# A Mamba block with an FP4 feed-forward on eight cores: feed-forward rounding, turns and output moved between groups, exponentials and copies alternated, last products added in pairs

## The chip, the cores and the metric

The kernel runs on the 8 cores of one Trainium2 chip. Each core takes 2 of the 16 sequences (256 tokens each, so 512 tokens) with all weights repeated, and no core talks to another. A core has four engines with an instruction stream each: PE (TensorE), DVE (VectorE), ACT (ScalarE) and POOL (GpSimd), and a fifth stream, SP, that issues DMAs. A stream runs strictly in the order in which it is written; streams meet only in semaphores. The metric is the device time of the slowest core, in microseconds (us), as the median of several runs.

## The reference

```python
xn = _layernorm(x, axis=-1)
x = x + mamba(xn, ...) + ffn(xn, ...)

# mamba: 128 model channels, 256 inner channels, 16 states
x_in, z = split(xn @ in_proj_w.T)
x_in = silu(causal_conv(x_in, 4 taps) + conv_b)
dbc = x_in @ x_proj_w.T                 # delta_in, B (16), C (16)
delta = softplus(delta_in @ dt_proj_w.T + dt_proj_b)
for every token:                        # h: 256 channels x 16 states
    h = exp(delta * A) * h + delta * B * x_in
    y = sum_over_states(h * C) + D * x_in
return (y * silu(z)) @ out_proj_w.T

# ffn: 352 hidden channels; every operand is rounded to FP4 (E2M1) in blocks of 16
h = silu(q(xn) @ q(w_gate).T) * (q(xn) @ q(w_up).T)
return q(h) @ q(w_down).T
def q(x):                               # blocks of 16 along the last dimension
    scale = max(max(abs(x)) / 6, 1e-12)
    return round_to_grid(x / scale) * scale
```

## The kernel before

Everything is float32. Channels lie on the 128 partitions, so the 256 inner channels make two halves, and the 512 tokens lie along the free dimension. The 16 states are worked on four at a time. That makes 8 groups n = 0 to 7: groups 0 to 3 are the four sets of states of half 0, groups 4 to 7 those of half 1. In a group there are four scans, j = 0 to 3, one state each. Scan (n, j) goes through these stations:

- ACT writes exp(delta * A) into one of two PSUM banks, `dA_ps[j % 2]` (`expo(n, j)`, L331). Since there are two banks, it has to wait until the scan two places earlier is over (L329).
- POOL makes the input term `dbx` for two states at once (`times_b(n)`, L681, 128x1024, two per group).
- DVE runs the recurrence in one scan instruction over 512 tokens into `hs` (L560).

Once all four scans of group n are over, PE, ACT and PE again reduce over the states:

- PE transposes the states in four quarters q (`turn_states(n, q)`, L715) into the two PSUM banks `turn_ps[q % 2]`.
- ACT copies each quarter to SBUF (`move_turned(n, q)`, L338). A bank is filled again once its copy is over.
- PE multiplies with C and adds over states (`sum_states(n)`, L740). In PE's stream `sum_states(n - 1)` stands between quarters 1 and 2 of group n.

So work on group n's states runs on PE and ACT while DVE scans group n + 1. Group 7 is not turned: its four products with C are formed elementwise in `prod` (POOL j = 0, 1 at L698, DVE j = 2, 3 at L573), which needs C times silu(z) first (POOL, L694).

Beside this main line runs the feed-forward's second rounding, of the hidden values `hid`. DVE takes block maxima (L590, in two halves) and makes scales (L620 to L624); POOL multiplies by the reciprocals (`by_rcp`, L226, 128x1408); DVE does `exponent` (L227), `step_up` (L233) and `step_off` (L234); POOL multiplies by the scales (`by_scale`, L236). Then PE transposes the result in three chunks (`turn_hq(c)`, L746), ACT copies each (`move_hq(c)`, L420), and PE multiplies with the weights (`out_ffn`, L870). For half 0, `start_y` (L730) puts D * x_in into the sum, and after group 3 the sum is copied (`move_yT(0)`, L426), turned back (`turn_y`, L883), gated on DVE (`gate_0`, L583) and projected (`out_mamba`, L875). `start_y(1)` does the first of these for half 1.

What sets the order around the change is the hand-written place of each call in its engine's stream. In ACT's stream of group n the order is two exponentials, two copies of quarters of group n - 1, two exponentials, two copies. The copies of the feed-forward stand in groups 5 and 6:

```python
                if n == 5:
                    move_hq(0)
                if n == 6:
                    move_hq(2)
                expo(n, 2)
                if n == 5:
                    move_yT(0)
                    move_hq(1)
```

At the end, PE adds the two POOL products into `y_ps[0]` by two identity matmuls (`join_product`, L890), adds the turned sum of half 1 (`join_y`, L895), projects DVE's two products separately (L875, 4 tiles each) and last the gated sum; DVE adds the result to `x_sb` (L634) and SP stores it.

## Time and profile before

| | us |
|---|---|
| median of the runs (3 runs, 95.09 to 95.32) | 95.27 |
| the profiled execution, its own time | 95.46 |
| its span (slowest core, first to last instruction) | 93.7 |
| spans of the eight cores | 92.0 to 93.7 |
| busy in the span: PE, DVE, POOL, ACT | 76.0, 69.8, 61.3, 60.0 |
| 32 scans on DVE | 37.1 |
| DVE idle ahead of scans, waiting for exponentials | 5.2 |

The profile is of one execution, on its slowest core, core 1. Busy time is summed over each engine's instructions, so it says where work is and not what the end waits for. For that, read the timeline of one engine at a time: a row gives the start, the length and, in brackets, how long the engine sat idle before it and on whose result. A row with x2 or x4 holds several instructions in a chain. 1.8 us of the execution's time (95.46 less 93.7) lie outside the span. In the profile, PE's granted clock is 1.00 at 2.4 GHz and 0.50 at 1.2 GHz.

### The profile page before, as it was taken

Reading aid. Unit: us, or ns where it says so; the run is one execution under the profiler, and the core shown is the slowest. Engines: PE = TensorE matmul, PEld = TensorE weight load, DVE = VectorE, ACT = ScalarE, POOL = GpSimd, SP = SyncE. Lnnn points to the kernel's source line nnn. Section 1 sums busy time; section 2 is a strip of 40 time slices with the busy share of each in tenths; the row PEclk is TensorE's granted clock in tenths of the full one; section 3 lists DMA queues with packets and bytes.
Section 4 is the critical chain, followed back from the end, with each engine's and each line's share of the span. In section 5 each row is a group of like instructions: output and inputs, shape, how many; then the busy total and the mean of one; then the engine's idle time right before and its main releaser. Section 6 shows DMA issues by size and latency. Waiting matters only on the chain.

```text
span 93.7 us, 1528 instructions; the slowest of 8 cores (92.0 to 93.7 us)
## 1 busy us (share of the span) xinstructions
PE 76.0 (81%) x583; PEld 52.2 (56%) x583; DVE 69.8 (75%) x93; ACT 60.0 (64%) x105; POOL 61.3 (65%) x38
## 2 busy tenths in 40 slices
PE   3962999999699998983693892699997899987960
PEld 2231966431235444762672681668985799754950
DVE  0078546997795996799999999998648999368330
ACT  5012734979907999988668775666699996194000
POOL 6600044419799693699999999999999991900000
PEclk9999999999999999999669569555999999999998
DMA  1999910000118649989970006500000000000003
GB/s 35 272 205 249 404 42 0 0 0 0 28 42 201 217 63 173 367 243 248 413 296 4 7 0 234 213 0 0 7 0 0 0 0 7 0 0 0 0 0 112
DMA packets 6258, 9.56 MB, mean 102 GB/s; under 512 B 1510, under 2 KB 4556, under 8 KB 6124
## 3 DMA queue, kind: packets, MB, share of 16 engines
q1 hardware_dynamic: 5980, 9.22, 32.5%
q10 hardware_dynamic: 272, 0.26, 0.9%
q8 instruction: 4, 0.07, 0.3%
q14 instruction: 2, 0.02, 0.0%
HBM read 8.07 MB, written 1.41 MB: 101 GB/s over the span
## 4 chain that ended last, share of the span: by engine, by line
PE 44%; DVE 20%; ACT 20%; DMA 7%; issue 5%; SPq 1%; DVEq 0%
DVE hs L560 13%; PE misc_ps L752 10%; PE turn_ps L715 8%; DMA conv_col<-in_L_attn_conv_w 7%; PE y_ps L740 5%; ACT dA_ps L331 4%; ACT hT L338 3%; PE misc_ps L875 3%; PE dA_ps L768 3%; PE misc_ps L870 3%; DVE misc_ps L590 2%; DVE fp_quotients L233 2%; DVE fp_steps L227 2%; PE y_ps L746 1%; ACT L408 1%
## 5 line engine op out<-in xcount | busy, mean ns | idle before, releaser
L560 DVE TENSOR_TENSOR_SCAN hs<-dA_ps,dbx 128x512 f32<-128x512 f32 x32 | 37.1, 1205 | 5.2 <-ACT dA_ps L331 5.2
L681 POOL TENSOR_TENSOR dbx<-u,b_rows 128x1024 f32<-128x1024 f32 x14 | 36.4, 2623 | 3.3 <-DMA b_rows<-bc_rows_dram 3.3
L715 PE MATMUL turn_ps<-ident,hs 128*128 128x128 f32 x112 | 19.5, 327 | 8.3 <-DVE hs L560 7.6
L331 ACT ACTIVATE dA_ps<-dt,A_col 128x510 f32<-128x510 f32 x32 | 21.8, 699 | 4.5 <-DVE hs L560 4.5
L715 PEld LDWEIGHTS turn_ps<-ident,hs 128*128 128x128 f32 x112 | 16.3, 202 | 11.5 <-DVE hs L560 8.5
L338 ACT COPY hT<-turn_ps 128x512 f32<-128x512 f32 x28 | 15.6, 596 | 6.5 <-PE turn_ps L715 6.5
L740 PE MATMUL y_ps<-hT,c_diag 128*32 128x128 f32 x224 | 9.8, 329 | 0.7 <-ACT hT L338 0.7
L740 PEld LDWEIGHTS y_ps<-hT,c_diag 128*32 128x32 f32 x224 | 7.6, 153 | 2.5 <-ACT hT L338 1.2
L226 POOL TENSOR_TENSOR fp_quotients<-fp_values,ffn_scale 128x1120 f32<-128x1120 f32 x1 | 2.1, 2097 | 9.2 <-DVE ffn_scale L224 9.2
L758 PE MATMUL misc_ps<-ident 128*128 128x512 f32 x4 | 3.8, 1101 | 1.5 <-POOL ident L642 1.5
L469 DVE BATCH_NORM_STATS2 stats<-x_sb 128x6 f32<-128x128 f32 x4 | 0.9, 280 | 4.9 <-DMA x_sb<-in_L_attn_x 4.9
L698 POOL TENSOR_TENSOR dbx<-hs,b_rows 128x512 f32<-128x512 f32 x2 | 2.5, 1285 | 2.1 <-DVE hs L560 2.1
L230 POOL TENSOR_TENSOR qx<-qx,qx_step 128x512 f32<-128x512 f32 x1 | 2.3, 2276 | 2.3 <-DVE qx_step L229 2.3
L752 PE MATMUL misc_ps<-xnT,inT 128*128 128x512 f32 x6 | 3.7, 711 | 0.0
L752 PE MATMUL misc_ps<-xnT,convT 128*128 128x512 f32 x8 | 3.6, 592 | 0.0
L768 PE MATMUL dA_ps<-dtwT,xp_nat 128*128 128x256 f32 x8 | 3.4, 568 | 0.0
L343 ACT ACTIVATE rstd<-meanvar 128x4 f32<-128x4 f32 x1 | 0.2, 206 | 4.2 <-DVE meanvar L472 4.2
L870 PE MATMUL misc_ps<-downT,hqT 128*128 128x128 f32 (+1 forms) x24 | 2.8, 274 | 0.0
L236 POOL TENSOR_TENSOR fp_quotients<-fp_quotients,ffn_scale 128x384 f32<-128x384 f32 (+1 forms) x3 | 2.4, 822 | 0.6 <-DVE fp_quotients L231 0.5
L870 PEld LDWEIGHTS misc_ps<-downT,hqT 128*128 128x128 f32 (+1 forms) x24 | 2.8, 191 | 0.0
L227 DVE TENSOR_SCALAR fp_steps<-fp_quotients 128x1120 int32<-128x1120 int32 (+1 forms) x2 | 2.6, 1322 | 0.0
L758 PEld LDWEIGHTS misc_ps<-ident 128*128 128x128 f32 x4 | 1.2, 323 | 2.6 <-POOL ident L642 1.5
(147 smaller groups left out, 134.2 us busy)
## 6 DMA issues: line engine op xcount, KB each, us to landing
b_rows<-bc_rows_dram SPq DMA_DIRECT2D x10, 512.0 KB, 8.0
c_diag_dram<-c_diag SPq DMA_DIRECT2D x1, 1024.0 KB, 5.7
c_diag<-c_diag_dram SPq DMA_DIRECT2D x2, 512.0 KB, 11.7
x_sb<-in_L_attn_x SPq DMA_DIRECT2D x1, 256.0 KB, 4.1
dtw_nat<-in_L_attn_dt_proj_w ACTq DMA_DIRECT2D x1, 256.0 KB, 3.9
xp_nat<-in_L_attn_x_proj_w SPq DMA_DIRECT2D x1, 256.0 KB, 4.9
in_nat<-in_L_attn_in_proj_w SPq DMA_DIRECT2D x1, 256.0 KB, 4.5
out<-x_sb SPq DMA_DIRECT2D x2, 128.0 KB, 2.1
```

What stands on the lines that cost most here:

```text
L227: exponent = lambda eng, q, stp: eng.tensor_scalar(stp.bitcast(I32), q.bitcast(I32), EXP_BITS, STEP_BITS, ALU.bitwise_and, ALU.bitwise_or)
L331: act.activation(cols(dA_ps[j % 2][:, :]), cols(dt[:, half, :]), ACT.Exp, scale=A_col[:, half, s:s + 1]).then_inc(exp_done, 1)
L338: act.copy(hT[:, n % 2, 4 * q:4 * q + 4, :].rearrange("p o d -> p (o d)"), turn_ps[q % 2][:, :]).then_inc(hT_moved, 1)
L560: dve.tensor_tensor_scan(out=hs[n % 3][:, TOK * j:TOK * j + TOK], data0=dA_ps[j % 2][:, :], data1=dbx[n % 3][:, j, :], initial=0.0, op0=AL ...
L681: pool.tensor_tensor(dbx[n % 3][:, 2 * p:2 * p + 2, :], u[:, half, :].unsqueeze(1).broadcast_to([P, 2, TOK]), b_rows[:, SG * sg + 2 * p:SG ...
L715: last = pe.transpose(turn_ps[q % 2][:, o * P:o * P + P], cols[:, 4 * q + o, :], ident[:, :])
L740: last = pe.matmul(y, lhsT=by_off(c_diag[:, sg, :])[:, off, :], rhs=hT[:, n % 2, off, :], start=False, stop=(n in (NSG - 1, STEPS - 2) and ...
L752: last = pe.matmul(ps, lhsT=l, rhs=r, start=(k == 0), stop=(k == len(lhs) - 1))
L758: pe.matmul(misc_ps[0][:, :], lhsT=ident[:, :], rhs=ident[:, :].unsqueeze(1).broadcast_to([P, TILES, P]), start=True, stop=True)
L768: return pe.matmul(dA_ps[0][:, DI * kb:DI * kb + DI], lhsT=xp_nat[:, c, kb * P:kb * P + P], rhs=dtwT[:, c, :], start=(c == 0), stop=(c == 1))
L870: pe.matmul(out_bank(t), lhsT=hqT[0:w, c, tok[t]], rhs=downT[0:w, c, :], start=(t % 2 == 0 and c == 0), stop=False, skip_group_check=True)
L875: last = pe.matmul(out_bank(t), lhsT=lhs[:, tok[t]], rhs=w, start=False, stop=stop, skip_group_check=True)
```

## The change

All of it moves calls in the streams, apart from the end, where products are added in pairs.

- **ACT.** Group n (1 to 7) now alternates: exponential 0, copy of quarter 3 of group n - 2, exponential 1, quarter 0 of group n - 1, exponential 2, quarter 1, exponential 3, quarter 2. The copies of the rounded hidden values stand one group earlier: chunk 0 ahead of exponential 2 of group 4, chunk 1 ahead of exponential 3 of group 4, chunk 2 ahead of exponential 2 of group 5. The copy of half 0's sum stands ahead of exponential 3 of group 5.
- **DVE.** Both block maxima follow the hidden product at the end of group 0, the scales come in the middle of group 1, `exponent` in the middle of group 2, `step_up` at its end, `step_off` in the middle of group 3.
- **POOL.** `by_rcp` comes after group 2's `dbx` instead of group 3's, `by_scale` after group 4's instead of group 5's. At the end POOL adds its two products into one.
- **PE.** `start_y(1)` moves from group 3 to group 1. `turn_hq` of chunks 0 and 1 goes ahead of quarters 2 and 3 of group 3, chunk 2 ahead of quarters 2 and 3 of group 4. Half of `out_ffn` moves to group 4. `sum_states(5)` goes behind two quarters of group 6. There is one `join_product` instead of two.
- **The end.** DVE adds its two products, one sequence after the other, and PE projects the sum: 4 tiles instead of 8.

```diff
--- ACT
-            for n in range(STEPS - 1):
+            for n in range(1, STEPS):
                 expo(n, 0)
+                if n >= 2:
+                    move_turned(n - 2, 3)
                 expo(n, 1)
...
-                    move_turned(n - 1, 0)
-                    move_turned(n - 1, 1)
+                move_turned(n - 1, 0)
+                if n == 4:
+                    move_hq(0)
                 if n == 5:
-                    move_hq(0)
-                if n == 6:
                     move_hq(2)
                 expo(n, 2)
+                move_turned(n - 1, 1)
+                if n == 4:
+                    move_hq(1)
                 if n == 5:
                     move_yT(0)
-                    move_hq(1)
                 expo(n, 3)
...
-                    move_turned(n - 1, 2)
-                    move_turned(n - 1, 3)
...
+                move_turned(n - 1, 2)
             move_turned(STEPS - 2, 3)
             move_yT(1)
--- DVE
-                    if n == 1 and j % 2 == 1:
-                        largest_hid(j // 2)
-                    if n == 2 and j == 3:
+                    if n == 1 and j == 1:
...
+                    if n == 2 and j == 1:
                         dve.wait_ge(qh_p, 1)
                         exponent(dve, *H_[2:]).then_inc(qh_v, 1)
-                    if n == 3 and j == 1:
+                    if n == 2 and j == 3:
                         dve.wait_ge(qh_v, 6)
                         step_up(dve, *H_[2:]).then_inc(qh_v, 1)
-                    if n == 3 and j == 3:
+                    if n == 3 and j == 1:
                         dve.wait_ge(qh_v, 7)
                         step_off(dve, *H_[2:]).then_inc(qh_v, 1)
...
+                if n == 0:
+                    largest_hid(0)
+                    largest_hid(1)
...
             times_c(2)
             times_c(3)
+            dve.wait_ge(multiplied, 2)
+            for b in range(SEQS):
+                dve.tensor_tensor(prod[:, 2, seq[b]], prod[:, 2, seq[b]], prod[:, 3, seq[b]], ALU.add).then_inc(multiplied, 1)
             dve.wait_ge(y_joined, 1)
--- POOL
                 times_b(n)
-                if n == 3:
+                if n == 2:
                     pool.wait_ge(qh_v, 5)
                     by_rcp(pool, *H_[0:3]).then_inc(qh_p, 1)
-                if n == 5:
+                if n == 4:
                     pool.wait_ge(qh_v, 8)
                     by_scale(pool, H_[0], H_[2]).then_inc(qh_p, 1)
...
+            pool.wait_ge(multiplied_p, 2)
+            pool.tensor_tensor(prod[:, 0, :], prod[:, 0, :], prod[:, 1, :], ALU.add).then_inc(multiplied_p, 1)
--- PE
-                if n == 6:
-                    sum_states(n - 1)
                 turn_states(n, 0)
                 turn_states(n, 1)
-                if 0 < n < 6:
+                if n > 0:
                     sum_states(n - 1)
+                if n == 3:
+                    turn_hq(0)
+                    turn_hq(1)
+                if n == 4:
+                    turn_hq(2)
                 turn_states(n, 2)
-                if n == 6:
-                    join_product(0)
                 turn_states(n, 3)
...
-                if n == 3:
+                if n == 1:
                     start_y(1)
-                    turn_hq(0)
-                    turn_hq(1)
                 if n == 4:
                     turn_y()
-                    turn_hq(2)
+                    out_ffn((0, 1))
                 if n == 5:
-                    out_ffn((0, 1))
                     out_ffn((2, 3))
...
-            join_product(1)
+            join_product()
             join_y()
-            for j in range(2):
-                pe.wait_ge(multiplied, j + 1)
-                out_mamba(prod[:, 2 + j, :], woT[:, 1, :], range(TILES))
+            for b in range(SEQS):
+                pe.wait_ge(multiplied, b + 3)
+                out_mamba(prod[:, 2, :], woT[:, 1, :], (2 * b, 2 * b + 1))
```

The compiled streams show where the moved calls end up. First ACT, from the last exponential of group 4 to the third of group 6, in the kernel before. L331 writes exponentials into `dA_ps`, L338 copies quarters of states, L420 copies a chunk of the rounded hidden values and L426 the sum of half 0.

```order
L331 ACTIVATE dA_ps<-dt,A_col 128x2x255 x2
L338 COPY hT<-turn_ps 128x512 x2
L420 COPY hqT<-misc_ps 128x512
L331 ACTIVATE dA_ps<-dt,A_col 128x2x255
L426 COPY yT<-y_ps 128x512
L420 COPY hqT<-misc_ps 128x512
L331 ACTIVATE dA_ps<-dt,A_col 128x2x255
L338 COPY hT<-turn_ps 128x512 x2
L331 ACTIVATE dA_ps<-dt,A_col 128x2x255 x2
L338 COPY hT<-turn_ps 128x512 x2
L420 COPY hqT<-misc_ps 96x512
L331 ACTIVATE dA_ps<-dt,A_col 128x2x255 x2
```

The same engine in the changed kernel, groups 4 and 5, beginning with exponential 1 of group 4 and the copy of quarter 0 of group 3.

```order
L331 ACTIVATE dA_ps<-dt,A_col 128x2x255
L338 COPY hT<-turn_ps 128x512
L420 COPY hqT<-misc_ps 128x512
L331 ACTIVATE dA_ps<-dt,A_col 128x2x255
L338 COPY hT<-turn_ps 128x512
L420 COPY hqT<-misc_ps 128x512
L331 ACTIVATE dA_ps<-dt,A_col 128x2x255
```

The first two chunk copies moved from group 5 to group 4, and each stands directly ahead of an exponential of group 4.

On PE, the kernel before has this from quarters 0 and 1 of group 3 on (L715 turns states, L740 sums, L730 is `start_y(1)`, L746 turns the hidden values):

```order
L715 MATMUL turn_ps<-ident,hs 128x128 x16
L740 MATMUL y_ps<-hT,c_diag 32x128 x16
L715 MATMUL turn_ps<-ident,hs 128x128 x8
L730 MATMUL y_ps<-D_diag,x_in 32x128 x16
L746 MATMUL misc_ps<-ident,fp_quotients 128x128 x8
L715 MATMUL turn_ps<-ident,hs 128x128 x8
L740 MATMUL y_ps<-hT,c_diag 32x128 x16
L715 MATMUL turn_ps<-ident,hs 128x128 x8
L883 MATMUL y_ps<-ident,yT 128x4x32 x4
L746 MATMUL misc_ps<-ident,fp_quotients 96x128 x4
```

The changed kernel has this from the same place on (its L716, L741, L747, L884 and L871 are the L715, L740, L746, L883 and L870 of before):

```order
L716 MATMUL turn_ps<-ident,hs 128x128 x16
L741 MATMUL y_ps<-hT,c_diag 32x128 x16
L747 MATMUL misc_ps<-ident,fp_quotients 128x128 x8
L716 MATMUL turn_ps<-ident,hs 128x128 x16
L741 MATMUL y_ps<-hT,c_diag 32x128 x16
L747 MATMUL misc_ps<-ident,fp_quotients 96x128 x4
L716 MATMUL turn_ps<-ident,hs 128x128 x8
L884 MATMUL y_ps<-ident,yT 128x4x32 x4
L871 MATMUL misc_ps<-downT,hqT 128x128 x6
```

The hidden values are turned in the middle of a group's turning now, behind the sum, where they stood at its end before.

## Rows read from the trace of the kernel before

**Rows 1.** Spans of the cores and their mean granted clock: the slowest core.

```profile
core 1: 93.7 us, clock 0.923
```

**Rows 2.** Waits, longest first: engine and line, waited for, total us, times, longest.

```profile
DVE hs L560 <- ACT dA_ps L331: 5.2, 5, 2.3
```

**Rows 3.** Timeline of DVE: start, us, instruction, count, idle before it and releaser.

```profile
39.95 2.33 DVE L560 TENSOR_TENSOR_SCAN hs<-dA_ps,dbx 128x512 f32<-128x512 f32 x2
42.20 0.87 DVE L590 TENSOR_REDUCE misc_ps<-fp_values 128x44 f32<-128x704 f32 x1
...
46.12 0.25 DVE L620 TENSOR_SCALAR qh_scale<-misc_ps 128x88 f32<-128x88 f32 x1
...
51.79 1.52 DVE L227 TENSOR_SCALAR fp_steps<-fp_quotients 128x1408 int32<-128x1408 int32 x1
...
56.99 2.32 DVE L560 TENSOR_TENSOR_SCAN hs<-dA_ps,dbx 128x512 f32<-128x512 f32 x2
59.24 1.59 DVE L234 SCALAR_TENSOR_TENSOR fp_quotients<-fp_steps,fp_quotients 128x1408 f32<-128x1408 f32 x1
60.76 4.55 DVE L560 TENSOR_TENSOR_SCAN hs<-dA_ps,dbx 128x512 f32<-128x512 f32 x4
66.37 2.34 DVE L560 TENSOR_TENSOR_SCAN hs<-dA_ps,dbx 128x512 f32<-128x512 f32 x2 [1.06 <-ACT dA_ps L331]
70.05 1.23 DVE L560 TENSOR_TENSOR_SCAN hs<-dA_ps,dbx 128x512 f32<-128x512 f32 x1 [1.34 <-ACT dA_ps L331]
...
82.73 2.34 DVE L560 TENSOR_TENSOR_SCAN hs<-dA_ps,dbx 128x512 f32<-128x512 f32 x2 [2.29 <-ACT dA_ps L331]
```

**Rows 4.** Timeline of ACT: copies and exponentials in groups 4 and 7.

```profile
60.53 0.59 ACT L338 COPY hT<-turn_ps 128x512 f32<-128x512 f32 x1 [0.49 <-PE turn_ps L715]
...
81.52 0.59 ACT L338 COPY hT<-turn_ps 128x512 f32<-128x512 f32 x1 [2.58 <-PE turn_ps L715]
82.00 0.70 ACT L331 ACTIVATE dA_ps<-dt,A_col 128x510 f32<-128x510 f32 x1
82.62 0.59 ACT L338 COPY hT<-turn_ps 128x512 f32<-128x512 f32 x1
```

**Rows 5.** Timeline of PE: group 3's and group 5's turning, at the two clocks.

```profile
59.37 1.97 PE L715 MATMUL turn_ps<-ident,hs 128*128 128x128 f32 x8 [2.67 <-DVE hs L560]
61.27 1.94 PE L740 MATMUL y_ps<-hT,c_diag 128*32 128x128 f32 x32
...
72.91 1.17 PE L715 MATMUL turn_ps<-ident,hs 128*128 128x128 f32 x8 [0.74 <-DVE hs L560]
74.01 1.11 PE L740 MATMUL y_ps<-hT,c_diag 128*32 128x128 f32 x32
```

**Rows 6.** Stretches: us, busy PE, PEld, DVE, ACT, POOL (instructions), PE clock, DMA.

```profile
50.00:51.90 1.90, 0.00 (x1) 0.00 (x0) 1.90 (x3) 1.90 (x4) 1.90 (x2) 0.99 0.00 0
51.90:55.20 3.30, 3.27 (x36) 2.84 (x40) 3.30 (x3) 2.51 (x5) 3.30 (x2) 0.50 0.02 5
57.00:58.60 1.60, 0.00 (x0) 0.00 (x0) 1.60 (x3) 0.66 (x2) 1.60 (x1) 1.00 0.71 271
58.70:65.50 6.80, 6.13 (x59) 4.95 (x63) 6.61 (x6) 4.47 (x8) 6.80 (x3) 0.50 0.16 65
```

**Rows 7.** Timeline of POOL.

```profile
47.65 2.60 POOL L226 TENSOR_TENSOR fp_quotients<-fp_values,qh_scale 128x1408 f32<-128x1408 f32 x1
50.21 12.87 POOL L681 TENSOR_TENSOR dbx<-u,b_rows 128x1024 f32<-128x1024 f32 x4
63.04 2.59 POOL L236 TENSOR_TENSOR fp_quotients<-fp_quotients,qh_scale 128x1408 f32<-128x1408 f32 x1
65.59 9.43 POOL L681 TENSOR_TENSOR dbx<-u,b_rows 128x1024 f32<-128x1024 f32 x4
```

**Rows 8.** Timeline of PE and DVE at the end.

```profile
87.75 1.95 PE L875 MATMUL misc_ps<-small_T,dbx 128*128 128x128 f32 x16
...
90.18 0.87 DVE L634 TENSOR_TENSOR x_sb<-misc_ps,x_sb 128x256 f32<-128x256 f32 x2 [1.48 <-PE misc_ps L875]
```

More of the change, by code:

```diff
@@ L426, in move_yT @@
                 act.copy(yT[:, :], y_ps[half][:, :]).then_inc(yT_moved, 1)
-            for n in range(STEPS - 1):
+            expo(0, 0)
+            expo(0, 1)
+            move_gate_up(0)
+            move_gate_up(1)
+            expo(0, 2)
+            expo(0, 3)
+            softplus_1()
+            move_down_xq()
+            silus()
+            for n in range(1, STEPS):
                 expo(n, 0)
+                if n >= 2:
+                    move_turned(n - 2, 3)
                 expo(n, 1)
-                if n == 0:
-                    move_gate_up(0)
-                    move_gate_up(1)
-                else:
-                    move_turned(n - 1, 0)
-                    move_turned(n - 1, 1)
+                move_turned(n - 1, 0)
+                if n == 4:
+                    move_hq(0)
                 if n == 5:
-                    move_hq(0)
-                if n == 6:
                     move_hq(2)
                 expo(n, 2)
+                move_turned(n - 1, 1)
+                if n == 4:
+                    move_hq(1)
                 if n == 5:
                     move_yT(0)
-                    move_hq(1)
                 expo(n, 3)
-                if n == 0:
-                    softplus_1()
-                    move_down_xq()
-                    silus()
-                else:
-                    move_turned(n - 1, 2)
-                    move_turned(n - 1, 3)
-            expo(STEPS - 1, 0)
-            expo(STEPS - 1, 1)
-            move_turned(STEPS - 2, 0)
-            expo(STEPS - 1, 2)
-            move_turned(STEPS - 2, 1)
-            expo(STEPS - 1, 3)
-            move_turned(STEPS - 2, 2)
+                move_turned(n - 1, 2)
             move_turned(STEPS - 2, 3)
@@ L601, in _ @@
                         gate_0()
-                    if n == 1 and j % 2 == 1:
-                        largest_hid(j // 2)
-                    if n == 2 and j == 3:
+                    if n == 1 and j == 1:
+                        dve.wait_ge(qh_v, 2)
+                        dve.tensor_scalar(qh_scale[:, 1, :], qh_max, 1.0 / 6.0, 1e-12, ALU.mult, ALU.max).then_inc(qh_v, 1)
+                        dve.wait_ge(qh_v, 3)
+                        dve.reciprocal(qh_rcp, qh_scale[:, 1, :]).then_inc(qh_v, 1)
+                        dve.wait_ge(qh_v, 4)
+                        dve.tensor_scalar(qh_scale[:, 2, :], qh_rcp, -SHRINK, None, ALU.mult).then_inc(qh_v, 1)
+                    if n == 2 and j == 1:
                         dve.wait_ge(qh_p, 1)
                         exponent(dve, *H_[2:]).then_inc(qh_v, 1)
-                    if n == 3 and j == 1:
+                    if n == 2 and j == 3:
                         dve.wait_ge(qh_v, 6)
                         step_up(dve, *H_[2:]).then_inc(qh_v, 1)
-                    if n == 3 and j == 3:
+                    if n == 3 and j == 1:
                         dve.wait_ge(qh_v, 7)
@@ L885, in turn_y, with join_product @@
                 last.then_inc(made["y"], 1)
-            def join_product(j):
-                pe.wait_ge(multiplied_p, j + 1)
-                pe.matmul(y_ps[0][:, :], lhsT=ident[:, :], rhs=prod[:, j, :], start=(j == 0), stop=False, skip_group_check=True)
+            def join_product():
+                pe.wait_ge(multiplied_p, 3)
+                pe.matmul(y_ps[0][:, :], lhsT=ident[:, :], rhs=prod[:, 0, :], start=True, stop=False, skip_group_check=True)
             def join_y():
```

7 lines of the change are left out of this document (removed).

## The prediction, made before the changed kernel ran

> **What bounds the kernel now.** First the spans of the cores: the slowest, core 1, has 93.7 us [rows 1], inside an execution of 95.46 us. That execution is 0.19 above the median of 95.27, so a change of the span is put on 95.27. Then the waits: DVE's scans waited 5.2 us for exponentials [rows 2], five times. The timeline of DVE says where. Up to the start of group 4 at 60.76 DVE has no idle time (from 39.95 on), because the rounding of the hidden values sits between its scans. From there on it idles: 1.06 ahead of group 5, 1.34 ahead of scan (5, 2), 2.29 ahead of (7, 2) [rows 3], and two short ones. Scans without a gap follow each other every (4.55 - 1.2) / 3 = 1.12 us [rows 3]. So the kernel has two stretches: up to 60.76 DVE's own work is the limit, after it the ring scan, turning on PE, copy on ACT, exponential on ACT, next scan.
>
> PE's price in this ring depends on its clock. Two quarters of turning take 1.90 from start to the next group at 1.2 GHz (59.37 to 61.27) and 1.10 at 2.4 GHz (72.91 to 74.01); a sum takes 1.94 and 1.11 [rows 5]. The clock was 0.50 in 51.9 to 55.2 and in 58.7 to 65.5, after stretches of nearly 2 us in which PE did nothing (50.0 to 51.9, 57.0 to 58.6) [rows 6]. From the end of turning one quarter, ACT's copy starts 1.16 after the turning began at the low clock (60.53 against 59.37, [rows 4, 5]); for the high one I take 0.75. On ACT a copy holds the stream for 0.48 and an exponential for 0.62 (81.52, 82.00, 82.62 [rows 4]); a scan can start some 0.73 after the start of its exponential (82.73 against 82.00, [rows 3, 4]).
>
> **Part 1: rounding moved forward, DVE.** The same instructions run between 39.95 and group 4, in another order, so DVE arrives there at the same time to within a few tenths. Two things move inside. The scales are ready after two maxima (0.8 each), two scans (2.24) and the three small steps (1.2, as from 46.12 to the next scan [rows 3]): 39.95 + 0.1 + 1.6 + 2.24 + 1.2 = 45.1 instead of 47.4. And `step_off` no longer stands behind the last scan of group 3: that scan now ends not at 56.99 + 2.32 = 59.3 but 1.3 later, about 60.6, when group 4 begins. PE starts on group 3's states that much later.
>
> How DVE and POOL get in each other's way: `exponent` took 1.52 at 51.79 [rows 3], and the four `dbx` products beside the three rounding steps took 12.87, against 9.43 for four without them [rows 7]: POOL lost 3.4 us. By the Trainium skill ("SBUF — State Buffer", Who interferes with whom) a DVE instruction with two SBUF inputs or in a two-port mode and a GpSimd instruction that reads SBUF shut each other out for a whole instruction; the trace agrees, and by that rule moving the rounding to other places could cost DVE up to one POOL product, 2.36, at each of three steps. The sum takes no such cost: both engines' rounds are unchanged in length (two scans 2.24, one product 9.43 / 4 = 2.36), so the steps meet a product's end as they do now; up to 1 us on top is in the range.
>
> **Part 2: POOL, and when the rounded values exist.** `by_rcp` starts at 45.2, POOL having waited for the scales, and takes 2.60. Four products of groups 3 and 4 with their stalls take 12.87: 45.2 + 2.6 + 12.9 = 60.7. Then `by_scale`, 2.59 [rows 7]: the values exist at 63.3. Before it was 63.04 + 2.59 = 65.63. So the early rounding gains only 2.3 us there, but the copy that needs it moves forward by a whole group.
>
> **Part 3: ACT waits for the turned hidden values, group 4.** The changed stream of ACT has `move_hq(0)` directly ahead of exponential (4, 2). It needs `turn_hq(0)` on PE, and that stands behind quarters 0 and 1 of group 3 and `sum_states(2)`, and needs `by_scale`. PE has then been idle for some 2 to 3 us, so the low clock applies: 60.65 + 1.90 + 1.88 = 64.4, copy at 64.4 + 1.16 = 65.6, exponential (4, 2) at 66.1, its scan at 66.85. Before, (4, 2) started at 60.76 + 2.24 = 63.0. Behind it the same happens in small: exponential, copy of quarter 1, `move_hq(1)` (0.5), exponential: scan (4, 3) at 66.1 + 0.62 + 0.48 + 0.5 + 0.73 = 68.45, ending at 69.65. Group 5 can begin at once (69.6), where it began at 66.37 [rows 3]: **+3.2 us**; the old gap of 1.06 ahead of it is gone, since only quarter 2 stands ahead of its exponential now.
>
> **Part 4: the same in group 5.** `move_hq(2)` stands ahead of exponential (5, 2) and needs, from 69.65 on, two quarters, `sum_states(3)` and the turning of chunk 2. All low: 0.05 + 1.90 + 1.88 + 1.1 = 4.9; all high: 0.05 + 1.1 + 1.05 + 0.7 = 2.9. PE idles from about 68 to 69.65, so it begins low; in 51.9 to 55.2 the clock came back after 3.3 us of work [rows 6], which would fall near the end of the sum. I take 4.3. Then the copy 0.5 and 0.73 to the scan: (5, 2) at 69.65 + 5.5 = 75.2. Before 70.05 [rows 3]: **+5.1**.
>
> **Part 5: groups 5 to 7 behind that.** From scan (5, 2) the stream is walked on at the high clock: (5, 3) 1.6 later (two copies between exponentials), the gating 0.6, four scans of group 6 without a gap (the early half of `out_ffn` delays group 5's turning by 0.7, which the slack of two scans covers), then (7, 2) is late by 0.95, because group 6's quarter 0 stands behind the rest of `out_ffn` and `out_mamba` on PE. Scans end 13.3 after (5, 2) starts. Before, it was 82.73 + 2.34 - 70.05 = 15.0. So 1.7 comes back, most of it from the old gap of 2.29: scans end at 88.5 instead of 85.07, **+3.4**. Moving `sum_states(5)` and `start_y(1)` is in this walk at no cost; the latter runs at 52 to 54, and quarter 0 of group 2 has to wait for it about 1 us, covered by DVE's rounding steps behind which exponential (3, 2) has 1.7 to spare.
>
> **Part 6: the end.** The eight tiles of products (1.95 for 16 passes [rows 8]) become four: -0.97. The pair add on DVE (two of 128x256; no row shows them, the nearest are the two adds into `x_sb`, 0.87 for both [rows 8]) runs while PE still joins, when DVE has nothing else to do; POOL's add (half a 1024-wide product, 1.2) starts after scan (7, 1) and is ready before PE has finished `sum_states(6)`. Without that cover each would cost its own length. One join less falls in an old gap. **-0.9**.
>
> Sum: 3.4 - 0.9 = +2.5, so 95.27 + 2.5 = 97.8.
>
> **The rivals.**
> A. *The clock is high in group 5 but low in group 4.* Then Part 4 gives 2.9 instead of 4.3: 96.4. For it: the clock stayed at 1.00 through several short pauses of PE.
> B. *The clock stays high through groups 4 and 5.* `by_scale` at 63.3 is then the later condition: copy at 64.0, scan (4, 2) at 65.25, group 5 at 68.0, scan (5, 2) at 72.2, scans end at 85.5; +0.4 - 0.9 = -0.5: 94.8, a little faster. For it: `start_y(1)` gives PE work in an early pause. Against it: by the walk PE has nothing to do from about 57.5 to 60.6. By the Trainium skill ("TensorE: Matmul & The Clock Gate", Part 1) the throttled clock is the default and activity releases it, which speaks against B as the rows do.
> C. *The chunk copies do not hold ACT, and POOL becomes the bound.* Then the gaps of 5.2 go, and `dbx` paces the scans: 63.3 + 6 x 2.36 = 77.4 for the last pair, scans end at 79.8, but then come C times silu(z), two half-wide products and the add on POOL, 2.36 + 2.36 + 1.2, and DVE's products get in their way for 1: POOL's sum is there at 84.3. Before, PE could not join until the last states were summed, 0.9 after the last scan's end at 85.07, so this is 1.7 earlier, and with the 0.9 of the end 2.6: 92.7, faster. It needs the hidden values turned by 61.6, 1.7 before they exist. Against it: nothing in the trace makes POOL that much quicker.
> D. *The pair adds and the spreading do not help at the end*, or the clock falls again in groups 6 and 7, where one sum and two quarters cost 1.6 more: 99.4.
>
> **How the numbers follow.** Forecast 0.50, A 0.18, B 0.15, C 0.09, D 0.08. Around the forecast itself 97.0 to 98.7 (where the clock comes back in either group, and a DVE step held by POOL). To leave out no more than 2 in 10, without C and D, the range is 94.5 to 98.9. A measurement tells about 0.3% (0.29 us) from no change: B splits into 0.10 faster, 0.04 same, 0.01 slower; with C that makes faster 0.19, same 0.05, slower 0.76.
>
> **What would show it.** Right: in the changed kernel ACT waits for the turning of the hidden values ahead of two L420 copies, near 61.9 to 65.6 and near 71 to 74; DVE idles ahead of scans (4, 2) and (5, 2) by 3 to 4 us each, and not ahead of (5, 0); group 4 begins near 60.6; the end from the last scan is 0.9 shorter. Wrong: these copies find their values ready (C), or PE's clock is 1.00 at 61 to 64 (B), or DVE's step instructions take over 2.5 us each (POOL in the way).

## The result, and the profile after

| | us | of the kernel before |
|---|---|---|
| kernel before, median of 4 | 95.29 | |
| changed kernel, median of 4 (101.05, 99.63, 106.57, 99.11) | 100.34 | 1.0435 [1.0363, 1.0507] |
| changed kernel again (x8), median of 4 | 98.53 | 1.0270 [1.0220, 1.0319] |
| changed kernel a third time (x11), median of 6 | 98.52 | 1.0232 [1.0147, 1.0317] |

The change makes the kernel slower. In two of the first four executions, 101.05 (the profiled one) and 106.57, some cores held a lower clock all along; here and below, ratios leave such executions out, while medians take all. The cores of the 101.05:

```profile
core 0: 99.0 us, clock 0.814
core 1: 99.0 us, clock 0.802
...
core 3: 94.3 us, clock 0.928
core 4: 97.9 us, clock 0.818
core 5: 98.4 us, clock 0.804
...
core 7: 95.8 us, clock 0.875
```

Cores 0, 1, 4 and 5 are not to be compared with [rows 1]. So the same kernel is read in the profiled execution of x8, 98.72 us, whose cores lie between 95.2 and 96.7 us. Its slowest core is core 0:

```profile
core 0: 96.7 us, clock 0.859
...
core 6: 95.2 us, clock 0.928
```

The waits, as in [rows 2], longest first (engine and line, waited for, total us, times, longest):

```profile
DVE hs L555 <- ACT dA_ps L331: 9.0, 5, 4.0
...
ACT hqT L420 <- PE misc_ps L747: 6.3, 2, 3.2
```

Scans waited 5.2 us for exponentials before and wait 9.0 now. The copies of the turned hidden values, L420, had no such wait and now have two, 6.3 us together. The timeline of DVE shows where, against [rows 3] (start, us, instruction, count, idle before it and releaser):

```profile
49.85 1.36 DVE L227 TENSOR_SCALAR fp_steps<-fp_quotients 128x1408 int32<-128x1408 int32 x1
...
57.15 1.59 DVE L234 SCALAR_TENSOR_TENSOR fp_quotients<-fp_steps,fp_quotients 128x1408 f32<-128x1408 f32 x1
58.67 4.55 DVE L555 TENSOR_TENSOR_SCAN hs<-dA_ps,dbx 128x512 f32<-128x512 f32 x4
...
67.17 1.22 DVE L555 TENSOR_TENSOR_SCAN hs<-dA_ps,dbx 128x512 f32<-128x512 f32 x1 [3.96 <-ACT dA_ps L331]
68.76 3.45 DVE L555 TENSOR_TENSOR_SCAN hs<-dA_ps,dbx 128x512 f32<-128x512 f32 x3 [0.37 <-ACT dA_ps L331]
76.14 1.22 DVE L555 TENSOR_TENSOR_SCAN hs<-dA_ps,dbx 128x512 f32<-128x512 f32 x1 [3.92 <-ACT dA_ps L331]
...
86.61 2.34 DVE L555 TENSOR_TENSOR_SCAN hs<-dA_ps,dbx 128x512 f32<-128x512 f32 x2 [0.39 <-ACT dA_ps L331]
...
93.17 0.87 DVE L633 TENSOR_TENSOR x_sb<-misc_ps,x_sb 128x256 f32<-128x256 f32 x2 [0.59 <-PE misc_ps L876]
```

The row at 58.67 holds scans (3, 2), (3, 3), (4, 0) and (4, 1), so group 4 begins at 58.67 + 2 x 1.12 = 60.9. The row at 67.17 is scan (4, 2), 3.96 late; 76.14 is (5, 2), 3.92 late; (7, 2) at 86.61 is only 0.39 late, where it was 2.29. On ACT in the same execution, the two L420 copies and what stands ahead of and behind the first:

```profile
62.20 0.59 ACT L338 COPY hT<-turn_ps 128x512 f32<-128x512 f32 x1 [0.44 <-PE turn_ps L716]
65.96 0.59 ACT L420 COPY hqT<-misc_ps 128x512 f32<-128x512 f32 x1 [3.18 <-PE misc_ps L747]
66.44 0.70 ACT L331 ACTIVATE dA_ps<-dt,A_col 128x510 f32<-128x510 f32 x1
...
74.93 0.58 ACT L420 COPY hqT<-misc_ps 96x512 f32<-96x512 f32 x1 [3.15 <-PE misc_ps L747]
```

ACT is idle for 3.18 us ahead of the copy, exponential (4, 2) stands right behind it in the stream, and scan (4, 2) starts 0.73 after that exponential. The same happens in group 5. What PE does meanwhile, as in [rows 5]:

```profile
61.04 1.97 PE L716 MATMUL turn_ps<-ident,hs 128*128 128x128 f32 x8 [2.92 <-DVE hs L555]
62.94 1.94 PE L741 MATMUL y_ps<-hT,c_diag 128*32 128x128 f32 x32
64.81 1.61 PE L747 MATMUL misc_ps<-ident,fp_quotients 128*128 128x128 f32 x8
...
70.04 1.97 PE L716 MATMUL turn_ps<-ident,hs 128*128 128x128 f32 x8 [1.62 <-DVE hs L555]
71.94 1.94 PE L741 MATMUL y_ps<-hT,c_diag 128*32 128x128 f32 x32
73.81 1.09 PE L747 MATMUL misc_ps<-ident,fp_quotients 128*96 128x128 f32 x4
```

1.97 and 1.94 are the durations of the low clock, and the chunks' 1.61 lies between the 1.97 (x1) and 1.09 (x4) of the two levels. The stretches agree (us, busy PE, PEld, DVE, ACT, POOL with instructions, PE clock, DMA):

```profile
61.00:64.30 3.30, 3.26 (x36) 2.78 (x40) 2.21 (x2) 1.35 (x3) 3.30 (x2) 0.50 0.65 154
70.00:74.30 4.30, 4.26 (x43) 3.41 (x44) 2.21 (x2) 1.52 (x3) 4.30 (x3) 0.50 0.02 4
```

POOL, as in [rows 7]:

```profile
45.54 2.59 POOL L226 TENSOR_TENSOR fp_quotients<-fp_values,qh_scale 128x1408 f32<-128x1408 f32 x1 [5.03 <-DVE qh_scale L603]
48.09 12.85 POOL L680 TENSOR_TENSOR dbx<-u,b_rows 128x1024 f32<-128x1024 f32 x4
60.91 2.59 POOL L236 TENSOR_TENSOR fp_quotients<-fp_quotients,qh_scale 128x1408 f32<-128x1408 f32 x1
```

The span divides into three parts, read off the DVE timelines of all eight cores. The first ends where group 4 starts, the second with the last scan, the third with the span (slowest core).

| kernel | group 4 starts, 8 cores | from there to the last scan's end, 8 cores | slowest core: its three parts, span |
|---|---|---|---|
| before | 59.9 to 61.6 | 23.7 to 24.3 | 60.76 + 24.31 + 8.63 = 93.7 |
| changed (x8) | 60.5 to 61.5 | 26.5 to 28.1 | 60.91 + 28.04 + 7.75 = 96.7 |

So the slowest core lost 3.7 us in groups 4 to 7 and got 0.9 back at the end.

### The profile page after: what moved, and what is told of

It reads as the page before. It is cut to its first block, busy times and chain, and to the rows that moved or that the text cites. A ratio compares the mean times of both kernels' runs of the same rounds, so it can differ in the third digit from the quotient of the medians.

```text
span 99.0 us, 1511 instructions; the slowest of 8 cores (94.3 to 99.0 us)
## 1 busy us (share of the span) xinstructions
PE 78.5 (79%) x573; PEld 53.6 (54%) x573; DVE 70.3 (71%) x95; ACT 59.6 (60%) x105; POOL 62.5 (63%) x39
## 4 chain that ended last, share of the span: by engine, by line
PE 47%; DVE 21%; ACT 17%; DMA 6%; issue 5%; DVEq 0%
DVE hs L555 13%; PE misc_ps L753 10%; PE turn_ps L716 9%; PE y_ps L741 8%; DMA x_sb<-in_L_attn_x 6%; PE misc_ps L876 3%; PE misc_ps L871 3%; ACT dA_ps L331 3%; PE dA_ps L769 3%; ACT hT L338 2%; PE misc_ps L747 2%; ACT hqT L420 2%; DVE fp_quotients L233 2%; DVE fp_steps L227 1%; ACT L408 1%
## 5 line engine op out<-in xcount | busy, mean ns | idle before, releaser
L716 PE MATMUL turn_ps<-ident,hs 128*128 128x128 f32 x112 | 20.4, 332 | 11.5 <-DVE hs L555 6.4
L331 ACT ACTIVATE dA_ps<-dt,A_col 128x510 f32<-128x510 f32 x32 | 22.0, 694 | 6.8 <-DVE hs L555 6.8
L716 PEld LDWEIGHTS turn_ps<-ident,hs 128*128 128x128 f32 x112 | 16.5, 195 | 15.0 <-DVE hs L555 7.5
L338 ACT COPY hT<-turn_ps 128x512 f32<-128x512 f32 x28 | 16.4, 587 | 4.0 <-PE turn_ps L716 4.0
L741 PE MATMUL y_ps<-hT,c_diag 128*32 128x128 f32 x224 | 10.3, 342 | 0.7 <-ACT hT L338 0.7
L741 PEld LDWEIGHTS y_ps<-hT,c_diag 128*32 128x32 f32 x224 | 7.7, 149 | 2.5 <-ACT hT L338 1.3
L226 POOL TENSOR_TENSOR fp_quotients<-fp_values,qh_scale 128x1408 f32<-128x1408 f32 x1 | 2.6, 2595 | 5.7 <-DVE qh_scale L603 5.7
L420 ACT COPY hqT<-misc_ps 128x512 f32<-128x512 f32 (+1 forms) x3 | 1.8, 586 | 6.0 <-PE misc_ps L747 6.0
L871 PE MATMUL misc_ps<-downT,hqT 128*128 128x128 f32 (+1 forms) x24 | 3.6, 308 | 0.0
L562 DVE TENSOR_TENSOR fp_values<-fp_values,misc_ps 128x352 f32<-128x352 f32 x3 | 1.6, 521 | 2.8 <-PE misc_ps L753 2.8
L871 PEld LDWEIGHTS misc_ps<-downT,hqT 128*128 128x128 f32 (+1 forms) x24 | 3.4, 223 | 0.0
L544 DVE TENSOR_TENSOR dbx<-u,turn_ps 128x512 f32<-128x512 f32 x2 | 1.4, 688 | 2.5 <-PE turn_ps L830 2.5
```

Source lines behind the costliest of these rows:

```text
L226: by_rcp = lambda eng, sc, src, q: eng.tensor_tensor(blk(q), blk(src), wide(sc, 2), ALU.mult)
L331: act.activation(cols(dA_ps[j % 2][:, :]), cols(dt[:, half, :]), ACT.Exp, scale=A_col[:, half, s:s + 1]).then_inc(exp_done, 1)
L338: act.copy(hT[:, n % 2, 4 * q:4 * q + 4, :].rearrange("p o d -> p (o d)"), turn_ps[q % 2][:, :]).then_inc(hT_moved, 1)
L420: act.copy(hqT[0:w, c, :], hq_bank(c)[0:w, :]).then_inc(moved["hq"], 1)
L716: last = pe.transpose(turn_ps[q % 2][:, o * P:o * P + P], cols[:, 4 * q + o, :], ident[:, :])
L741: last = pe.matmul(y, lhsT=by_off(c_diag[:, sg, :])[:, off, :], rhs=hT[:, n % 2, off, :], start=False, stop=(n in (NSG - 1, STEPS - 2) and ...
```

## The experiments

Each ratio is to the kernel before measured together with the run, with its 95% interval. The parts of the span, as in the table above (the end is that of the slowest core):

| run | group 4 starts | groups 4 to 7 | end | median us | ratio |
|---|---|---|---|---|---|
| x9, early rounding alone | 60.3 to 61.6 | 25.2 to 25.7 | 8.3 | 97.43 | 1.0165 [1.0105, 1.0225] |
| x2, alternation alone | 59.8 to 62.1 | 22.9 to 23.5 | 9.1 | 95.87 | 0.9996 [0.9969, 1.0022] |
| x3, pairs alone | 59.7 to 62.0 | 23.7 to 24.3 | 7.5 | 95.41 | 0.9953 [0.9915, 0.9990] |
| x1, copies back | 60.2 to 62.4 | 24.0 to 25.3 | 7.5 | 96.62 | 1.0071 [1.0032, 1.0110] |
| x5, turning back too | 59.7 to 61.1 | 22.8 to 23.7 | 7.7 | 94.67 | 0.9834 [0.9784, 0.9885] |
| x4, changed, clock kept | 59.8 to 61.5 | 24.26 to 24.29 | 7.5 | 95.62 | 0.997 (of the medians) |
| x6, before, clock kept | 59.3 to 61.6 | 23.7 | 8.6 | 96.50 | 1.0030 [0.9979, 1.0082] |
| x7, x5, clock kept | 60.2 to 62.3 | 21.74 to 21.78 | 7.8 | 93.23 | 0.9742 [0.9690, 0.9795] |
| x10, x7, projection later | 59.7 to 61.4 | 20.85 to 20.87 | 9.1 | 93.53 | 0.9766 [0.9703, 0.9830] |
| x12, x10, no POOL add | 60.1 to 61.7 | 20.84 to 20.87 | 9.1 | 93.54 | 0.9766 [0.9728, 0.9805] |

**x1: the chunk copies back in groups 5 and 6.** All else as in the changed kernel, with `out_ffn` whole in group 5.

```diff
-                if n == 4:
+                if n == 5:
                     move_hq(0)
-                if n == 5:
+                if n == 6:
                     move_hq(2)
...
-                if n == 4:
-                    move_hq(1)
                 if n == 5:
                     move_yT(0)
+                    move_hq(1)
```

> The changed kernel with one thing undone: ScalarE copies the turned hidden chunks in groups 5 and 6 again (chunk 0 ahead of exponential (5,2), chunk 1 ahead of (5,3), chunk 2 ahead of (6,2)), and out_ffn is whole in group 5 again. Everything else of the change stays. Theory (the early chunk copies hold ScalarE): the idle time ahead of scans (4,2) and (5,2), 3.9 us each in the changed kernel, falls away or to under 1 us, and the time drops from about 99.4 to 93.8 us (92.5 to 95.0). Rival 1 (the early rounding puts VectorE and GpSimd in each other's way): the time stays above 97. Rival 2 (the strict alternation of exponentials and copies is what costs): stays above 97 too. A new wait that may appear: turning the chunks ahead of quarters 2 and 3 of group 3 holds quarter 2's copy and so exponential (5,0), by 2 to 3 us at the low clock.

Measured 96.62, 1.9 below the changed kernel and 0.7% above the one before: outside the 92.5 to 95.0 on record, because the wait that the expectation named last did appear. The DVE timeline of its core 5 (span 94.9):

```profile
64.87 2.34 DVE L554 TENSOR_TENSOR_SCAN hs<-dA_ps,dbx 128x512 f32<-128x512 f32 x2 [0.20 <-ACT dA_ps L331]
70.00 2.34 DVE L554 TENSOR_TENSOR_SCAN hs<-dA_ps,dbx 128x512 f32<-128x512 f32 x2 [2.80 <-ACT dA_ps L331]
```

Scan (4, 2) at 64.87 is 0.20 late instead of 3.96, so the copy in ACT's stream was the holder there. But 2.80 us stand ahead of group 5. PE's timeline in the same execution, group 3's turning with the sum and the chunks between, says why:

```profile
62.50 1.97 PE L715 MATMUL turn_ps<-ident,hs 128*128 128x128 f32 x8 [2.92 <-DVE hs L554]
64.40 1.95 PE L740 MATMUL y_ps<-hT,c_diag 128*32 128x128 f32 x32
66.28 1.97 PE L746 MATMUL misc_ps<-ident,fp_quotients 128*128 128x128 f32 x8
68.04 1.17 PE L715 MATMUL turn_ps<-ident,hs 128*128 128x128 f32 x8
```

And ACT's, the copy of quarter 2:

```profile
68.79 0.59 ACT L338 COPY hT<-turn_ps 128x512 f32<-128x512 f32 x1 [2.84 <-PE turn_ps L715]
```

Quarters 2 and 3 (68.04) stand behind the two chunks (66.28), and exponential (5, 0) stands behind quarter 2's copy (68.79). The turning of the hidden values in the middle of a group is a second wait, hidden in the changed kernel behind the first.

**x5: the turning back at the end of a group as well.**

```diff
+                turn_states(n, 2)
+                turn_states(n, 3)
                 if n == 3:
                     turn_hq(0)
                     turn_hq(1)
-                if n == 4:
-                    turn_hq(2)
-                turn_states(n, 2)
-                turn_states(n, 3)
```

(`turn_hq(2)` then follows `turn_y`.)

> The kernel of x1 (chunk copies back in groups 5 and 6) with one more thing undone: TensorE turns the hidden chunks behind all four quarters of groups 3 and 4 again, as in the kernel before. x1's profile shows 2.80 us of idle time ahead of scan (5,0), where ScalarE waited 2.84 us for quarter 2 of group 3, which stood behind the chunks. Theory: that gap shrinks to about 1.1 us (the clock is still low there) and the time falls by some 1.7 us from x1's 96.6, to 94.9 (94.2 to 95.6). Rival (the gap is the clock's alone, the place of the chunks does not matter): stays at 96.3 or more.

Measured 94.67; by its ratio 1.7% faster than before. By the ratios, the two waits in series cost 1.0270 - 0.9834 = 4.4%, 4.2 us; undoing the copies (1.0270 to 1.0071) is 1.9 of it, undoing the turning (to 0.9834) 2.3, each to some 0.6 us by the intervals.

**x9, x2 and x3: one part of the change alone.** x9 moves the rounding on DVE and POOL as the change does, x2 alternates ACT's stream and puts `sum_states(5)` behind two quarters, x3 adds the last products in pairs; the rest is as before. The diffs are those parts of the change's own.

> The kernel before with the early rounding alone (VectorE's and GpSimd's parts in the places of the changed kernel; TensorE and ScalarE as before). Theory: VectorE reaches group 4 at the same time, but the last scan of group 3 now ends 1.3 us later, so TensorE starts turning group 3 that much later at the low clock, and the gap ahead of (5,0), 1.06 us before, grows to about 2.3: slower by 1.0 to 1.4 us (96.9 against 95.7). That the rounded values exist 2.3 us earlier helps nobody there, since start_y(1) runs until then. Rival (early rounding is free or gains): 95.7 or less.

> The kernel before with the alternation alone: exponential, copy, exponential, copy on ScalarE, and sum_states(5) behind two quarters of group 6; rounding, turning of hidden chunks, their copies and the end as before. Theory: the alternation is harmless or gains: the gap of 1.06 ahead of scan (5,0) shrinks to about 0.2, the one of 2.29 ahead of (7,2) by about 1; 94.3 us (93.5 to 95.0). Rival 2 (the alternation costs): above 96, with idle time ahead of scans in every group from 4 on.

> The kernel before with the pair adds at the end alone. Theory: four tiles less on TensorE at the end, adds hidden: 0.9 us off, 94.4 us (94.0 to 94.8). Rival (the adds of VectorE and GpSimd hold up the end): no change or slower than 95.3.

The early rounding alone costs 1.65%. PE's timeline in x9, core 4:

```profile
61.69 1.97 PE L716 MATMUL turn_ps<-ident,hs 128*128 128x128 f32 x8 [4.06 <-DVE hs L560]
```

DVE's timeline there, scans (4, 2) and (5, 0) with the ones behind them:

```profile
64.92 2.34 DVE L560 TENSOR_TENSOR_SCAN hs<-dA_ps,dbx 128x512 f32<-128x512 f32 x2 [1.05 <-ACT dA_ps L331]
68.69 2.34 DVE L560 TENSOR_TENSOR_SCAN hs<-dA_ps,dbx 128x512 f32<-128x512 f32 x2 [1.43 <-ACT dA_ps L331]
```

PE starts on group 3's states at 61.69 after 4.06 us of idling. That is 0.1 us behind the start of group 4 on this core; before, it was 1.4 ahead of it (59.37 against 60.76 [rows 5, 3]), since `step_off` no longer stands behind group 3's last scan. So (4, 2) is late by 1.05 and (5, 0) by 1.43. Alternation takes 0.8 us out of groups 4 to 7 (22.9 on most cores against 23.7), but its end is longer, 9.1 against 8.6, and the time does not change. The pair adds shorten the end by 0.9 us (7.4 to 7.7 on the eight cores against 8.3 to 8.65), and 0.45 us of it (0.47% of 95.87) reaches the time. A part of the rest can be seen: an execution's time less the span of its slowest core is 2.04 to 2.05 us on average in every version with POOL's add (x1, x3, x4, x5, x7, x8, x10, x11) and 1.78 to 1.83 in every one without it (before, x2, x6, x9, and x12, which keeps DVE's add). So that add goes with some 0.25 us outside the span; no run shows why. x2 and x3 gained less than expected; x9 lost about 1.6 us where 1.0 to 1.4 were expected. So the 1.7% of x5 belongs to the parts together. The sum of the three ratios' effects would be +1.1%. I read it so: with alternation only quarter 0 stands ahead of exponential (4, 2), and the late start of PE in x9 then holds nobody much (0.19 in x5). No run separates this pair alone. And x5 has one thing more that none of the three has, `start_y(1)` in group 1: in x9 it still takes 1.11 us of PE right ahead of the turning of chunk 0 and of group 4's quarters, for which ACT waits 0.72 us. What moving it is worth was not tested.

**x4, x6 and x7: what the clock is worth.** Two idle multiplications of the identity with `x_in` (128x512 each) go ahead of group 3's turning on PE, into a free PSUM bank. x4 is the changed kernel with these and one more ahead of group 4's turning, x7 is x5 with the two, x6 is the kernel before with one ahead of group 2's turning and two ahead of group 3's.

```diff
+                if n == 3:
+                    pe.wait_ge(hid_done, TILES)
+                    for _ in range(2):
+                        pe.matmul(misc_ps[1][:, :], lhsT=ident[:, :], rhs=x_in[:, 0, :], start=True, stop=True)
                 turn_states(n, 0)
```

> The changed kernel with idle time of TensorE filled: two identity matmuls of 128x512 ahead of group 3's turning and one ahead of group 4's, into a bank that nothing reads. They add work and change no result. Theory (the size missed by the prediction is the clock: at 1.2 GHz the two waits for turned chunks are 3.2 us each on core 7): the clock stays at its high level at 61 to 64 and 69 to 73 on cores that are not disturbed, the two copy waits fall to 1.5 and 1.3 us, and the time drops by 2.5 to 3.5 us, to about 96.3. Rival (the clock is not the matter, the waiting order is): same time as the changed kernel or up to 1 us more.

> The kernel before with idle TensorE filled: one identity matmul of 128x512 ahead of group 2's turning and two ahead of group 3's; they write a bank that nothing reads. It tells whether the filling that took 3.8 us off the changed kernel is a gain of its own or one that only the changed order needed. Theory: the clock is high through group 4 here too, but the hidden chunks cannot be turned before GpSimd is done at 65.6 and hold group 4's turning until then, so only 0.3 to 1.0 us come off: 95.0 against 95.9. Rival (the low clock costs both kernels alike): 3 us or more off, 92.5.

> The kernel of x5 with two idle-time matmuls ahead of group 3's turning. Theory: early rounding, alternation, pair adds, late copies and a high clock together leave no gap ahead of (5,0) and about 0.2 ahead of (5,2): 93.4 us (92.6 to 94.2), faster than the kernel before by 2.5. Rival (something else bounds groups 5 to 7, such as the products on GpSimd): no better than x5.

x4 took 95.62 (95.26, 95.63, 95.62, 101.23), 2.9 us less than the changed kernel with more work on PE. PE's timeline on its core 4:

```profile
58.54 1.88 PE L916 MATMUL misc_ps<-x_in,ident 128*128 128x512 f32 x4
61.63 1.17 PE L718 MATMUL turn_ps<-ident,hs 128*128 128x128 f32 x8 [1.21 <-DVE hs L557]
...
64.14 1.09 PE L749 MATMUL misc_ps<-ident,fp_quotients 128*128 128x128 f32 x8 [0.31 <-POOL fp_quotients L238]
```

A stretch of the same core, with the columns of [rows 6]:

```profile
62.00:66.00 4.00, 3.38 (x52) 2.82 (x50) 1.80 (x2) 2.10 (x5) 4.00 (x2) 1.00 0.65 135
```

The fillers (58.54) cut PE's pause from 2.92 to 1.21, and the clock is 1.00 where it was 0.50. Turning takes 1.17 for 1.97, and chunk 0 now waits for POOL's values, 0.31. Scans (4, 2) and (5, 2) are late by 2.25 and 1.85 on all eight cores, so the ordering keeps a price even at the high clock.

In the kernel before, fillers gain nothing (1.003, where 0.3 to 1.0 us were expected). But x6 is a weak test, for there they end 2.2 to 2.6 us ahead of group 3's turning, and on seven of the eight cores the clock was at 0.50 to 0.58 from 61 to 63 us all the same. PE's timeline on x6's core 0:

```profile
60.20 1.98 PE L715 MATMUL turn_ps<-ident,hs 128*128 128x128 f32 x8 [2.25 <-DVE hs L560]
```

And on its core 2, the only one on which the clock stayed at 1.00:

```profile
57.93 1.17 PE L715 MATMUL turn_ps<-ident,hs 128*128 128x128 f32 x8 [2.24 <-DVE hs L560]
...
64.27 1.09 PE L746 MATMUL misc_ps<-ident,fp_quotients 128*128 128x128 f32 x8 [1.99 <-POOL fp_quotients L236]
```

On core 2 the faster turning ended only in a wait of 1.99 for POOL's values, and groups 4 to 7 took 23.7 as on the other seven, and as on six of eight cores before. The two cores of the kernel before with 24.2 and 24.3 are those whose clock was still 0.50 at 63 to 65 us. The clock is worth as much as stands behind PE: up to 0.6 us on a core before, 0.9 us from x5 to x7 (0.9834 to 0.9742; in groups 4 to 7 alone 1.0 to 1.9), 2.9 in the changed kernel. x7's 93.23 is close to the expected 93.4, though 0.49 stood ahead of (5, 0) where no gap was expected. At 0.974 of the time before it beats both kernels, and no version was faster.

**x10 and x12: what is left at the end.** x10 is x7 with `out_mamba` of half 0 moved from group 5 to behind `sum_states(5)`. x12 is x10 without POOL's add, with two joins as before.

```diff
                 turn_states(n, 1)
                 if n > 0:
                     sum_states(n - 1)
+                if n == 6:
+                    pe.wait_ge(gated, 1)
+                    out_mamba(yg[:, 0, :], woT[:, 0, :], range(TILES))
```

> The kernel of x7 with the projection of half 0 (out_mamba, 8 passes, 1.06 us) moved on TensorE from the end of group 5's turning to behind sum_states(5). x7's profile shows 1.78 us idle ahead of scan (7,2), where ScalarE waited 2.05 us for quarter 0 of group 6, and TensorE was busy with out_ffn and this projection. Theory: the gap shrinks to about 0.9 and 0.9 us come off: 92.3 against x7's 93.2. Rival (the time only moves to the wait for quarters 2 and 3 of group 6 and the last sum): no change.

> The kernel of x10 without GpSimd's add of its two products: TensorE joins them with two identity matmuls, as in the kernel before. In x10's profile scan (7,2) waits 0.89 us instead of x7's 1.78, but the time did not fall: TensorE waits 0.64 us ahead of the join for GpSimd's add, which took 1.61 us, and VectorE's two products took 2.92 us where they took 1.27 in the kernel before. Theory (GpSimd's chain is the limit at the end, and the two engines hold each other up over their SBUF inputs): without the add the join starts 0.6 us earlier and VectorE is held once less; 92.9 us (92.5 to 93.3) against x10's 93.5. Rival (TensorE's own chain is the limit): the second join costs its 0.96 us and the time rises to 94.

Both expectations missed: 93.53 and 93.54 against 93.23, no change. x10's scans end 0.9 earlier, counted from group 4's start (20.87 against 21.76), and its end is 1.3 longer. PE's timeline at the end of x7 (core 5, group 4 from 62.28):

```profile
83.81 1.11 PE L740 MATMUL y_ps<-hT,c_diag 128*32 128x128 f32 x32 [0.78 <-ACT hT L338]
85.18 1.12 PE L890 MATMUL y_ps<-dbx,ident 128*128 128x512 f32 x2 [0.26 <-POOL dbx L699]
```

And of x10 (core 0, group 4 from 61.36):

```profile
82.83 1.11 PE L740 MATMUL y_ps<-hT,c_diag 128*32 128x128 f32 x32 [0.71 <-ACT hT L338]
84.58 1.12 PE L890 MATMUL y_ps<-dbx,ident 128*128 128x512 f32 x2 [0.64 <-POOL dbx L699]
```

From group 4's start, the last sum starts after 21.53 and 21.47: the projection only moved from ahead of quarter 0 to ahead of quarter 2, and the sum over group 6 needs both. The join starts after 22.90 and 23.22, because POOL's add is later. POOL's timeline in x10, its add:

```profile
82.92 1.61 POOL L699 TENSOR_TENSOR dbx<-dbx 128x512 f32<-128x512 f32 x1
```

DVE's in x10, its two products:

```profile
82.15 2.92 DVE L567 TENSOR_TENSOR dbx<-hs,b_rows 128x512 f32<-128x512 f32 x2
```

DVE's two products took 2.92 and POOL's add 1.61; with the add gone (x12) the products took 1.85, and in x2, where they ran beside nothing on POOL, 1.27. By the Trainium skill ("SBUF — State Buffer", Who interferes with whom) a VectorE instruction with two SBUF inputs and a GpSimd instruction that reads SBUF exclude each other; these rows agree. x12's join starts after 22.47, without a wait, but has four passes, 1.98 for 1.12: the second join costs what the add's wait had cost.

**x8 and x11: the changed kernel again.** Nothing is edited; they ask whether the first measurement's size repeats.

> The changed kernel itself, unchanged, for a profile of an execution in which no core is held back from outside, on the same chip as x5 to x7. Theory: 99.3 us (98.6 to 100.0); TensorE's clock at 0.50 on the slowest core during the turning of group 3 and again of group 4, ScalarE waiting over 3 us for each of two chunk copies there.

> The changed kernel once more, unchanged, five rounds. It tells which of its two ratios holds, 1.044 (from two executions of the first measurement, 99.1 and 99.6) or 1.027 (x8). Theory: a slowest core whose clock is low in groups 3 and 4's turning and nowhere disturbed gives 98.3 to 98.8, a ratio of 1.027; executions above 99 are those in which cores of a die show a third, lower clock. Rival (the low clock also falls elsewhere in some executions, so the time is spread up to 99.6 without that): a ratio near 1.035.

98.53, just under the expected 98.6 to 100.0, and 98.52, as expected: the first size does not repeat. In the first measurement, the slowest cores of 99.63 and 99.11 had spans of 97.6 us (clock 0.843) and 97.1 (0.895); in x11 the six executions' slowest cores ran from 95.2 to 96.9.

## Why the prediction was right or wrong

The forecast was 97.8, slower. Slower is right, and so is the mechanism, ACT held by the chunk copies, though a second holder on PE was missed. The size measured first, 100.34 by its median and 99.1 to 99.6 in the two executions that the ratio counts, lies above the range, whose top was 98.9. The two repeats, put on 95.29, give 97.9 and 97.5.

- **Part 1, rounding on DVE.** Right. Group 4 starts at 60.9, forecast about 60.6, and among cores where it did before (60.3 to 61.6 in x9 against 59.9 to 61.6). The lock that was left out of the sum cost nothing: `exponent` took 1.36, `step_off` 1.59. The prediction gave PE's later start no price of its own; the early rounding alone, behind which that start is late, costs 1.65% (x9).
- **Part 2, POOL.** Right. The values exist at 60.91 + 2.59 = 63.5, forecast 63.3; the four products took 12.85, forecast 12.87.
- **Part 3, the wait in group 4.** Right. Copy at 65.96 (forecast 65.6), scan (4, 2) at 67.17 (66.85), and its removal in x1 ends the wait. The prediction put +3.2 on the copy in ACT's stream. x1 shows that most of that would also have come from the turning on PE, had the copy been elsewhere: 2.80 ahead of group 5. The prediction did not see this second holder.
- **Part 4, the wait in group 5: the step that failed.** It took 4.3 between the bounds of 4.9 (all low) and 2.9 (all high). On the slowest core the copy came 74.93 - 69.96 = 4.97 after group 4's end, the low bound, and scan (5, 2) was at +6.2 instead of +5.5. The 4.3 rested on 51.9 to 55.2, where the clock was back after 3.3 us of work. The other low stretch of the same rows, 58.7 to 65.5, stayed at 0.50 for 6.8 us [rows 6] and was left aside; in x8 the clock was at 0.50 from 70.0 to 74.3 and on to 76.0. The other cores of x8 show a scale: late by 3.93 on core 1, 3.4 on cores 2 to 5, 3.18 on core 6, 3.07 on core 7; and 1.85 on all cores of x4. The 4.3 was about right for the middle cores, but the metric is the slowest of eight. When a term depends on when a core's clock comes back, the slowest core is likely to be one with the worst value (cores 0 of x8 and 2 of x11, both 3.9 late), so the low bound was the value to take.
- **Part 5, groups 5 to 7.** From scan (5, 2) to the last scan's end it took 88.95 - 76.14 = 12.8, forecast 13.3: (7, 2) was late by 0.39 and not by 0.95. This nearly cancelled Part 4's error, so that the repeats come so near to 97.8 is in part luck. From group 4's start to the last scan's end, the forecast was 88.5 - 60.6 = 27.9 and x8 took 28.04.
- **Part 6, the end.** Right inside the span: 7.75 instead of 8.63, -0.9. Outside it, 0.25 us come back that the sum put at nothing, and alone (x3) the adds give half of the 0.9 in the time.
- **Rival B** (clock high throughout, 94.8) is what x4 built: scan (4, 2) is 2.25 late, near the 2.25 by the rival's own times (65.25 less 63.0), chunk 0 waits for POOL, groups 4 to 7 take 24.3, and the kernel is at 95.62, about the time before. The rival was priced well; only its condition did not hold. What x4 filled is the pause that the prediction gave against this rival, "nothing to do from about 57.5 to 60.6" (2.92 us, up to 61.04, in x8). **Rival C** did not happen.
- **The sum.** The span grew by 3.0 (forecast 2.5): 3.7 in groups 4 to 7 where 27.9 - 24.3 = 3.6 were forecast, -0.9 at the end as forecast, and +0.15 ahead of group 4 where 60.6 meant -0.2. Outside the span lie 2.0 us instead of 1.8.

**What stays open** is the 0.6 to 1.1 us between 99.11 and 99.63 of the first measurement and the repeats' medians. Neither of the two executions was profiled. The parts that the runs do show could add up to them: a core that starts group 4 at 61.6 (x11's core 7), takes 28.1 for groups 4 to 7 (x8's core 1) and 7.75 for the end has a span of 97.5, and with 2.0 outside it 99.5. (x1, which is the changed kernel up to there, had a core that started group 4 at 62.4.) That is arithmetic over different cores, and no profiled execution had them together. Either way the range was too narrow at its top: it took the spread of one core's clock, and not that of the largest of eight cores' sums.

## What to carry to other kernels

When a copy or product that depends on another engine is moved earlier in an in-order stream, ask what it now stands ahead of, and check each queue that it passes: here two placements, on ACT and on PE, cost 1.9 and 2.3 us, and undoing one only uncovered the other. Where a term depends on the granted clock and the time is that of the slowest of many cores, take the worst bound for the term. A pause of PE ahead of work that others wait for can be filled with a cheap idle product (2.9 us gained here), but only where PE's answer is on the path, and only if the clock really stays up: in the kernel before it did so on one core of eight, and gained nothing even there.
